# Four layers of attention and feed-forward on one core: LayerNorm rows written by ScalarE instead of VectorE

**Profiler page.** How to read it: one execution, slowest core, us unless ns; L and a number is a source line. 1 busy time by engine, 2 the same in 40 slices (tenths; PEclk the granted TensorE clock), 3 DMA queues, 4 the chain that set the end, 5 groups by cost and what they waited for, 6 DMA issues and landing times. The chain is left out here.

```text
span 1579.0 us, 31322 instructions
## 1 busy us (share of the span) xinstructions
PE 1122.7 (71%) x9737; PEld 774.8 (49%) x9737; DVE 1022.0 (65%) x2904; ACT 709.6 (45%) x1435; POOL 747.9 (47%) x816
## 2 busy tenths in 40 slices
PE   3788888238889878978878645312786988788870
PEld 1455555125666656756556422101464656566760
DVE  5577786677666775437677866686566757665452
ACT  1355555114665544445556533211454655444540
POOL 0132430102243345658788767786056424454575
PEclk9999999558999988989999867555898999889895
DMA  8546456035545403322121200230333442123452
GB/s 198 67 75 77 65 68 194 0 50 167 76 58 71 57 28 99 98 61 59 54 55 48 77 4 14 30 110 0 45 50 48 74 61 41 54 75 106 122 155 79
DMA packets 124560, 113.29 MB, mean 72 GB/s; under 512 B 11728, under 2 KB 112720, under 8 KB 123984
## 3 DMA queue, kind: packets, MB, share of 16 engines
q1 hardware_dynamic: 116240, 94.87, 31.5%
q0 software_dynamic: 8192, 16.79, 3.6%
HBM read 44.51 MB, written 29.36 MB: 47 GB/s over the span
## 5 line engine op out<-in xcount | busy, mean ns | idle before, releaser
L1681 DVE TENSOR_REDUCE neg_max<-bank 128x4 f32<-128x512 f32 x384 | 251.5, 684 | 131.9 <-PE bank L1178 130.2
L897 ACT ACTIVATE probs<-bank 128x512 f32<-128x512 f32 x384 | 212.8, 596 | 185.9 <-PE bank L1205 185.0
L1176 PE MATMUL bank<-mask_b,ident_b 128*128 128x512 bf16 x384 | 154.9, 403 | 83.3 <-DMA k_rows<-area 39.2
L1178 PE MATMUL bank<-k_rows,q_rows 96*128 96x256 bf16 x768 | 155.0, 284 | 0.0
L890 ACT ACTIVATE q_rows<-bank 32x512 bf16<-32x512 bf16 x192 | 102.9, 582 | 115.7 <-PE bank L1188 112.1
L694 POOL CAST area<-area 128x1024 bf16<-128x1024 f32 x36 | 37.3, 1036 | 224.2 <-DMA k_rows<-area 173.9
L1195 PE MATMUL bank<-ident_b,mask_b 128*128 128x512 bf16 x384 | 136.2, 396 | 3.0 <-ACT probs L897 1.8
L1205 PE MATMUL bank<-q_rows,k_rows 128*128 128x128 bf16 x1536 | 138.1, 224 | 0.0
L613 POOL TENSOR_SCALAR rstd_a<-meanvar 128x4 f32<-128x4 f32 x30 | 6.9, 230 | 274.4 <-DVE meanvar L1637 195.0
L1205 PEld LDWEIGHTS bank<-q_rows,k_rows 128*128 128x128 bf16 x1536 | 114.3, 101 | 29.0 <-issue 4.7
L1219 PE MATMUL bank<-probs,v_aug 128*32 128x128 f32 x3072 | 111.7, 287 | 0.6
(11 more groups left out here) (257 smaller groups left out, 2841.9 us busy)
## 6 DMA issues: line engine op xcount, KB each, us to landing
q_rows<-area SPq DMA_DIRECT2D x144, 128.0 KB
k_rows<-area SPq DMA_DIRECT2D x288, 64.0 KB
ctxT<-ctx_t SPq DMA_DIRECT2D x24, 256.0 KB, 8.8
moe_rows<-m2b SPq DMA_DIRECT2D x4, 1536.0 KB, 15.2
q_rows<-moe_rows SPq DMA_DIRECT2D x24, 256.0 KB
moe_rows<-work SPq DMA_DIRECT2D x24, 256.0 KB
room<-moe_rows SPq DMA_DIRECT2D x24, 256.0 KB
moe_rows<-v_aug SPq DMA_DIRECT2D x24, 256.0 KB
```

The lines of the kernel that those rows point to most:

```text
L897: act.activation(probs[j].rearrange("p a b -> p (a b)"), T_BANK[j % 2][:], ACT.Exp).then_inc(exp_done, 1)
L1176: pe.matmul(dst[:], ident_b[:], bcast(mask(b, t), 4), start=True, stop=False)
L1178: mm = pe.matmul(dst[:, 256 * i:256 * i + 256], q_rows[b][SCORE_ROWS, 2 * j + i, tok], k_rows[b][SCORE_ROWS, :, 2 * j + i, tok], start=Fal ...
L1681: dve.tensor_reduce(neg_max[:, 4 * j:4 * j + 4], S_BANK[j % 2][:].rearrange("p (h k) -> p h k", h=4), AX.X, ALU.max, negate=True).then_inc ...
```

**Timings so far.**

| what | before |
|---|---|
| time, median of 3 runs (range) | 1576.99 us (1574.09 to 1577.12) |
| the profiled execution's own time; its span | 1580.99 us; 1579.0 us |
| busy: PE, DVE, ACT, POOL | 1122.7, 1022.0, 709.6, 747.9 us |
| attention 0: spreads to `k_rows` issued (L478) | 59.56 us or earlier, to 241.67 us |
| attention 1: the same | 399.88 us or earlier, to 545.05 us |
| attention 2: the same | 1159.87 us or earlier, to 1323.03 us |
| L613, add of epsilon by POOL, 128x4 | 30 instructions, mean 230 ns |
| L1655, rows `xn` by DVE | 88 instructions, median 340 ns; four take 1.11 or 1.12 us |
| L1644, rows `xn_all` by DVE | 32 instructions, median 340 ns; four took 1.77 us at 169.35 |
| L1032, the same rows by ACT in another stage | 40 instructions, median 478 ns |
| L615, the power by POOL | 30 instructions, median 1037 ns |

**Computes.**

```python
# x: 32 sequences of 128 tokens, 128 features; attention with 16 heads of 8 in layers 0, 1 and 3
def _layernorm(x, eps=1e-5):
    return (x - mean(x)) / sqrt(var(x) + eps)
x = x + tanh(g_xattn[0]) * L0_xattn(_layernorm(x), ctx, ctx, mask, ...)
x = x + tanh(g_ffn[0])   * L0_ffn(_layernorm(x), weight, bias)      # FP8 quantised, one scale for all of x
x = x + tanh(g_xattn[1]) * L1_xattn(_layernorm(x), ctx, ctx, ...)
x = x + tanh(g_ffn[1])   * L1_ffn(_layernorm(x), ...)               # two of eight experts
x = x + tanh(g_xattn[2]) * L2_xattn(_layernorm(x), ctx, ctx)        # per token, over the heads
x = x + tanh(g_ffn[2])   * L2_ffn(_layernorm(x), ...)
x = x + tanh(g_xattn[3]) * L3_xattn(_layernorm(x), ctx, ctx, mask, ...)
x = x + tanh(g_ffn[3])   * L3_ffn(_layernorm(x), ...)
```

**Modification.** In the three attentions the rows of groups 2 to 7 are written by ScalarE, which computes `rstd * x + shift`, and in attention 0 so are the rows of `xn_all` for groups 0 to 6. GpSimd forms `shift = -mean * rstd` with two more passes over 128x4 elements, after the power. The rows `xn` are written in a group's first tile after the fourth exponential, those of `xn_all` in the fourth tile between the second exponential and the third. VectorE keeps the statistics and the largest magnitudes, and waits until the rows of the group before are written ahead of new statistics. The rows of the first two groups of each attention and of the last group of `xn_all` stay as they were.

```diff
@@ -613,6 +613,18 @@
                 pool.tensor_scalar(rstd_a[:], meanvar[:, :, 1], LN_EPS, None, ALU.add).then_inc(pool_steps, ch.one())
                 pool.wait_ge(pool_steps, ch.count)
                 pool.tensor_tensor(rstd[:], rstd_a[:], minus_half[:, 0:TG], ALU.pow).then_inc(rstd_ready, 1)
+
+            def inv_std_and_shift(count):
+                pool.wait_ge(stats_ready, count)
+                waits_apart(pool)
+                pool.tensor_scalar(rstd_a[:], meanvar[:, :, 1], LN_EPS, None, ALU.add).then_inc(pool_steps, ch.one())
+                pool.wait_ge(pool_steps, ch.count)
+                pool.tensor_tensor(rstd[:], rstd_a[:], minus_half[:, 0:TG], ALU.pow).then_inc(pool_steps, ch.one())
+                pool.wait_ge(pool_steps, ch.count)
+                pool.tensor_tensor(shift[:], meanvar[:, :, 0], rstd[:], ALU.mult).then_inc(pool_steps, ch.one())
+                pool.wait_ge(pool_steps, ch.count)
+                waits_apart(pool)
+                pool.tensor_scalar(shift[:], shift[:], -1.0, None, ALU.mult).then_inc(rstd_ready, 1)
 
             def inv_std_of(variance, part, result, ready, done, count, scale=1.0):
 
@@ -714,10 +726,10 @@
                         else:
                             counts = (2 * gp + 2 * b + 2, 2 * gp + 2 * b + 3)
                         for i, count in enumerate(counts):
-                            inv_std(count)
+                            inv_std_and_shift(count)
                             if i == len(counts) - 1 and not last:
                                 split(gp + b + 2, 0)
-                walk(pool, body, ch, 12)
+                walk(pool, body, ch, 20)
 
             def attention(a):
                 def add_bias(n):
@@ -728,7 +740,7 @@
                 def body(gp, first, last, a=a):
                     for gr, b, is_first, left in groups(gp, first, last):
                         if left >= 2:
-                            inv_std(L0[a] + gr + 3)
+                            inv_std_and_shift(L0[a] + gr + 3)
                             split(gr + 2, a)
                         if a == 2 and is_first:
                             split_biases(0)
@@ -744,7 +756,7 @@
                         if left == 1:
                             route_std(NCH * (a - 1) + 1)
                 pool.wait_ge(setup_dve, 2)
-                walk(pool, body, ch, 10)
+                walk(pool, body, ch, 14)
                 for t in range(TG):
                     add_bias(NT - TG + t)
 
@@ -819,18 +831,6 @@
                 token_std(0)
                 pool.wait_ge(scattered[3], 16 * 2 * TC)
                 products(0)
-                def inv_std_and_shift(count):
-                    pool.wait_ge(stats_ready, count)
-                    waits_apart(pool)
-                    pool.tensor_scalar(rstd_a[:], meanvar[:, :, 1], LN_EPS, None, ALU.add).then_inc(pool_steps, ch.one())
-                    pool.wait_ge(pool_steps, ch.count)
-                    pool.tensor_tensor(rstd[:], rstd_a[:], minus_half[:, 0:TG], ALU.pow).then_inc(pool_steps, ch.one())
-                    pool.wait_ge(pool_steps, ch.count)
-                    pool.tensor_tensor(shift[:], meanvar[:, :, 0], rstd[:], ALU.mult).then_inc(pool_steps, ch.one())
-                    pool.wait_ge(pool_steps, ch.count)
-                    waits_apart(pool)
-                    pool.tensor_scalar(shift[:], shift[:], -1.0, None, ALU.mult).then_inc(rstd_ready, 1)
-
                 at = 3 * NG
                 for n in range(NT):
                     g, t = divmod(n, TG)
@@ -907,6 +907,14 @@
                     act.wait_ge(r_filled, R0[a] + 3 * n + 2)
                     act.activation(headsT[:], R_BANK[:, 0:P], ACT.Copy).then_inc(r_read, 1)
 
+                def normed_rows(p, count, dst, done):
+                    act.wait_ge(rstd_ready, count + 1)
+                    for t in range(TG):
+                        at = tile(TG * p + t)
+                        to = xn[:, t, :] if dst is xn else dst[:, bass.ds((TG * p + t) * P, P)]
+                        ins = act.activation(to, at, ACT.Identity, bias=shift[:, t:t + 1], scale=rstd[:, t:t + 1])
+                    ins.then_inc(done, 1)
+
                 if start:
                     for p in range(2):
                         take_xnT(p)
@@ -929,12 +937,17 @@
                             if left >= 2 and t == 2:
                                 take_q(gr + 2)
                             exp(n, 1)
+                            if a == 0 and t == 3 and not is_first_group(first, b):
+                                normed_rows(gr - 1, 2 * gr + 2 if not last else 13 + b, xn_all, rows0_ready)
                             if a and left < 2 and t == 1:
                                 take_routed(NG * (a - 1) + 2 - 2 * left)
                             if has_prev and a > 0:
                                 take_headsT(n - 1)
                             exp(n, 2)
                             exp(n, 3)
+                            if left >= 2 and t == 0:
+                                act.wait_ge(prep_filled, 4 * (G0[a] + gr + 1) + 1)
+                                normed_rows(gr + 2, L0[a] + gr + 2 if a or (first and b == 0) else 2 * gr + 1, xn, xn_ready)
                             if left >= 2 and t == 1:
                                 take_xnT(gr + 2)
                             if left >= 2 and t == 2:
@@ -1645,6 +1658,9 @@
                                             meanvar[:, t, 0:1], rstd[:, t:t + 1], ALU.subtract, ALU.mult)
                 ins.then_inc(dve_steps, ch.one())
                 dve.wait_ge(dve_steps, ch.count)
+                amax_of(g)
+
+            def amax_of(g):
                 dve.tensor_reduce(amax[:, bass.ds(g, 1)], xn_all[:, bass.ds(g * GT, GT)], AX.X, ALU.max,
                                   apply_absolute_value=True).then_inc(dve_steps, ch.one())
 
@@ -1760,6 +1776,10 @@
                             has_prev = not (is_first and t == 0)
                             has_next = left >= 1 or t < TG - 1
                             if t == 0 and left >= 2:
+                                if not is_first:
+                                    dve.wait_ge(xn_ready, XA[a] + gr + 2)
+                                if a == 0 and not (first and b <= 1):
+                                    dve.wait_ge(rows0_ready, gr - 1)
                                 norm_stats(gr + 2, xc - NT + TG * (gr + 3), x_written if a else x_loaded)
                             if a and left == 1 and t in (0, 2):
                                 route_stats(NCH * (a - 1) + t // 2)
@@ -1780,9 +1800,6 @@
                                 split_max(n + 1)
                             if has_prev and a > 0:
                                 add_out(n - 1)
-                            if t == 0 and left >= 2:
-                                dve.wait_ge(prep_filled, 4 * (G0[a] + gr + 1) + 1)
-                                norm(gr + 2, L0[a] + gr + 2 if a or (first and b == 0) else 2 * gr + 1)
                             if a and left < 2 and t == 0:
                                 route_norm(NG * (a - 1) + (0 if left == 1 else 2))
                                 route_norm(NG * (a - 1) + (1 if left == 1 else 3))
@@ -1791,11 +1808,14 @@
                             if a and left == 1 and t == 3:
                                 put(NCH * (a - 1))
                             if a == 0 and not is_first_group(first, b):
-                                norm_count = 2 * gr + 2 if not last else 13 + b
                                 if t == 2:
+                                    dve.wait_ge(xn_ready, gr + 3 if left >= 2 else NG)
+                                    if not (first and b == 1):
+                                        dve.wait_ge(rows0_ready, gr - 1)
                                     norm_stats(gr - 1, TG * gr)
                                 if t == 3:
-                                    normed(gr - 1, norm_count)
+                                    dve.wait_ge(rows0_ready, gr)
+                                    amax_of(gr - 1)
                 walk(dve, body, ch, DVE_PER_TRIP[a])
                 normalise(NT - 1)
                 if a > 0:
@@ -1833,6 +1853,7 @@
                 dve.wait_ge(dve_steps, ch.count)
 
             def feed_forward0():
+                dve.wait_ge(rows0_ready, NG - 1)
                 norm_stats(NG - 1, NT)
                 normed(NG - 1, 15)
                 dve.wait_ge(dve_steps, ch.count)
@@ -2198,7 +2219,7 @@
 
 
 PHASES = 7
-DVE_PER_TRIP = (24, 18, 18)
+DVE_PER_TRIP = (22, 18, 18)
```

More of the change, by code:

```diff
@@ L333, in program @@
             hidT_filled hidT_taken x_mixed t_stats_ready t_rstd_ready v_cleared bias3_ready mix_ready x_scaled
-            pair_filled""".split()
+            pair_filled rows0_ready""".split()
         (loaded, w_loaded, init_pool, init_dve, setup_act, setup_dve, x_loaded, x_written, stats_ready,
@@ L346, in program @@
```

(2 more changed lines are left out.)

**Estimate beforehand.** The prediction saw two competing limits, the tile chain (PE, VectorE, ScalarE) and a loop of transfers. Attention 1 at 0 us, attention 0 at -3 us and attention 2 at +4 us gave +1 us: 1578 us, range 1568 to 1586.

**Effect.** Run time went up by 0.67%.

| what | before | after |
|---|---|---|
| time, median of 16 runs each (range) | 1577.57 us (1568.00 to 1586.85) | 1588.49 us (1581.03 to 1594.66) |
| ratio after to before, 95% interval | | 1.0067 (1.0045 to 1.0088) |
| the profiled execution's own time; its span | 1580.99; 1579.0 us | 1587.57; 1585.8 us |

The kernel became slower by 0.67%. The medians differ by 10.9 us, the two profiled spans by 6.8 us only; single executions of one kernel scatter over 14 to 19 us, so a pair of profiles shows where a loss lies better than how large it is.

What follows compares the result with a forecast made beforehand.

Steps and rivals of the forecast that it cites:

- Attention 2, +4 us forecast: In attention 2, ScalarE stands still for GpSimd where VectorE had waited, and the shift comes later: +4 us.
- the first two groups at 2 us each: In attention 2, the first two groups are bound by GpSimd and each lose about 2 us.
- Attention 0, -3 us forecast: In attention 0, four VectorE passes fewer for the quantised feed-forward; slack takes most of the gain, leaving -3 us.
- a ScalarE gap: In attention 0, idle ScalarE time into which the feed-forward's rows were said to fall; no size given.
- earlier statistics: In attention 0, the split follows directly on GpSimd's power; statistics done sooner give perhaps 0.3 us, less two added small passes.
- the last group would give 1.8 us: In attention 0, the last group waits for no spread, so its 1.8 us gain was counted.
- Attention 1, 0 us forecast: In attention 1, second tiles of later groups come 1.5 us later, but about 2.5 us of slack swallows it: 0 us.
- The strongest way to the other side: In attention 0, spreads land earlier, six or seven groups at 1.8 us count in full: 1566 us; chance of faster 0.30.
- the loop of transfers: Competing limit beside the tile chain: spreads of rows that GpSimd's split and PE wait for; most groups keep about 2.5 us slack.

**Why the prediction was wrong.**

The prediction was 1578 us (1568 to 1586), a change within 0.2%; measured were 1588.49 us, slower by 0.67%.

**Main cause.** In each attention ScalarE now writes four rows of normalised data per group ahead of the copy of the maxima. Its program runs in order, so while the rows wait for GpSimd's power and shift, the ready maxima wait too, and with them PE and VectorE. In the third group of attention 2, where GpSimd is splitting biases, ScalarE stood still for 13.71 us, and the attention became 5.8 us longer (184.99 to 190.79). With the same passes moved behind the copies it took 186.57 us and the kernel 1.0009 of before (interval 0.9992 to 1.0026). With attention 2 alone put back to VectorE these were 186.56 us and 1.0013 (1.0000 to 1.0026), though 4.6 us of what this profile gained lie in an untouched stage at the start. The Trainium skill, "PSUM — Partial Sum Buffer", section "Engine vs sequencer instructions", says that "ScalarE/VectorE/GpSimdE queues are strict FIFO"; the trace agrees, with maxima ready at 1197.96 and copied at 1208.66.

**Attention 2, +4 us forecast: right in mechanism, too small.** I foresaw that ScalarE would stand still where VectorE had, and that its working ahead would be lost. I priced the first two groups at 2 us each; 5.8 us were measured, or 4.2 us against the kernel with attention 2 alone put back. The groups were the second and the third. The second, with a wait of 6.57 us, cost 0.5 us, and the third, with its 13.71 us, cost 3.3. Another 2.2 us came in the fourth, but with attention 2 put back this group was 2.0 us longer too, so they can't be laid to the rows. With GpSimd's shift passes left out the attention still took 190.64 us, so they alone are not the cause; up to 2.3 us may hang on them where the stall is.

**Attention 0, -3 us forecast: the step that failed.** It was said that the rows of the feed-forward fall into a ScalarE gap, that earlier statistics would bring the split forward by 0.3 us less the two added passes, and that the last group would give 1.8 us. In the profile attention 0 became 2.1 us longer (175.48 to 177.55). The sum did not follow from its own terms: for attention 2 the added passes were priced at 0.7 us, more than the 0.3 us they are set against here, so each split had to come later and not earlier.

From the fifth spread on each group took 0.8 to 0.9 us longer. The trace shows a loop there that the prediction did not have. VectorE's small cast of the next group's first maxima stands still until the second subtraction of GpSimd's split ends (198.74 before, 199.84 after), and that split, in which GpSimd cuts the projections into parts, comes behind GpSimd's power and, now, its shift. From GpSimd's first pass to the end of the cast it took 7.96 us before and 8.67 after: the shift's 0.71 us in full. The other half, from the cast before (169.13 and 169.45) to the first pass (190.78 and 191.17), stayed as it was, 21.65 and 21.72 us. So the 1.8 us taken off VectorE in that half brought nothing. The rows `xn` delayed the copy of the second tile there, which came 8.44 us after that of the first tile, against 7.74 before. I had entered this delay for attention 1 and not for attention 0.

Two changed kernels show that this loss can be undone from either side. Without the shift passes attention 0 took 173.72 us and the kernel 1.0024 of before; with the shift kept and the rows `xn` moved behind the copy it took 172.82 us. And with the rows `xn` alone on ScalarE, where no shift stands ahead of the splits after the first, it took 177.85 us. So shift and place both count in attention 0, and how much each has is not parted. In the last group the feed-forward's rows went in front of an exponential of the last tile, where no gap was: VectorE waited 1.94 us for them, so that the 1.8 us were not gained.

**Attention 1, 0 us forecast: right in this profile.** The second tile did come about 1.5 us later, and PE's waits for the spread shrank from 14.8 to 9.5 us; the attention was 168.08 us before and 168.44 after. With the rows `xn` alone on ScalarE, whose attention 1 is the same code, one profile shows 171.89 us; why is open.

**The strongest way to the other side,** that the loop of transfers would let the feed-forward's part count in full, did not come about as told, though that part alone does gain: 0.9953 and 0.9975 in two comparisons. Its profiles show attention 0 as good as unchanged (175.36 and 174.54 us) and 5.9 and 5.8 us less in the tail of attention 1, whose instructions it does not touch; there the granted TensorE clock averaged 0.97 against 0.90 before. In the kernel before PE waited 2.33 us for the last spread of attention 1, and then the granted clock fell from 1.00 to 0.50, the lower of its two levels; with that part alone there was neither in the matching stretch. Whether the edit or the single execution decides that was not tried.

**What stays open.** The two profiles account for 6.8 of the medians' 10.9 us: the profiled execution of the kernel before was 3.4 us slower than its median, that of the kernel after 0.9 us faster. And the parts do not add up: the product of their ratios leaves 0.45% to 0.67% of the whole change unexplained. Stages with the same code differ by as much. Ahead of the second spread of attention 0, two of eight profiles are 3 to 5 us shorter than the others, with a shorter wait of PE for the first spread (5.40 against 10.15 us in one pair); the tail of attention 1 differs by 5.9 us. So I can't assign the rest.

**What to carry to other kernels.**

Work moved to a less busy engine takes on the order of that engine's program: ask what stands right behind the new place, and whether the engine can now stand still for something while a waiting copy is ready. A wait on VectorE and the same wait on ScalarE don't cost the same, since another chain hangs behind each. Put such work behind the last instruction that others wait for, and check every stage, since in one pair of profiles the same four passes cost 0.4 us in one attention and 5.8 us in another. And where a small pass is added to GpSimd, look at what its later, longer passes hold up on VectorE.

**What the runs showed of the hardware.**

A VectorE cast of 128x16 float32 to bfloat16, 0.17 us where nothing holds it, took 4.93 us at 1192.45 in the kernel after, until GpSimd's pass over 64x3072 (6.00 us from 1191.35) ended; in the third group of attention 2 it holds up the tile chain in both kernels alike (4.94 us before). In attention 0 the same cast took 0.86 us at 197.88 before and 2.02 us at 197.82 after, each time until GpSimd's subtraction over 128x1024 had ended. The Trainium skill, "SBUF — State Buffer", section "Who interferes with whom", calls the port pair that VectorE and GpSimd share an exclusive lock for VectorE instructions in a 2-port mode, which a cast can enter: the one that issues second blocks fully. The trace agrees: the long cast was issued after GpSimd's pass, and ended at 1197.38 where the pass ended at 1197.35.

Four ScalarE passes of 128x128 with scale and bias from SBUF took 1.64 us, where VectorE needed 1.11 us for the same rows.

A stretch whose instructions are the same, the tail of attention 1, took 61.73 us at a mean granted TensorE clock of 0.90 in the kernel before and 55.91 us at 0.97 with the feed-forward's rows alone on ScalarE. In the first PE stood still for a spread:

```profile
553.59 0.38 PE L1176 MATMUL bank<-mask_b,ident_b 128*128 128x512 bf16 x1 [2.33 <-DMA k_rows<-area]
```

Up to 554 the granted clock was 1.00 (the level of 2.4 GHz), from 555 to 557 it was 0.50 (1.2 GHz), and from 558 to 564 it was 1.00 again. In the second, PE's longest wait in the matching part was 1.50 us, and the clock stayed at 1.00. So the time of a stage that nobody touched can move by more than a small change is worth. That the change caused it is not shown.
